# First attention stage of a graph network: GpSimd adds the destination's right row to the last 8 list columns, VectorE to the others

### What does this kernel compute?

```python
def _gatv2_conv(x, src, dst, Wl, bl, Wr, br, att, bias, Hh, Cc):
    s, d = _add_self_loops(src, dst)
    xl = (x @ Wl + bl).reshape(N, Hh, Cc)
    xr = (x @ Wr + br).reshape(N, Hh, Cc)
    e = jax.nn.leaky_relu(xl[s] + xr[d], NEG_SLOPE)
    logits = jnp.einsum('ehc,hc->eh', e, att)
    m = jax.ops.segment_max(logits, d, num_segments=N)
    a = jnp.exp(logits - m[d])
    denom = jax.ops.segment_sum(a, d, num_segments=N)
    a = a / (denom[d] + 1e-16)
    out = jax.ops.segment_sum(xl[s] * a[:, :, None], d, num_segments=N)
    return out.reshape(N, Hh * Cc) + bias
```

### What does the change do?

With 12 heads, GpSimd now waits, after it has issued a tile's gathers, until they have landed and until `at_z` is free, adds the right row to the last 8 columns of the list, counts that in `pool_put`, and waits for it before it goes on to the extra blocks and the next tile. VectorE adds the right row to the other columns (20, 16, 12 or 8 of them), counts the buffer as free as before, and then waits for `pool_put` before it forms the list's logits. The second convolution (1 head) keeps the old order. The right row that GpSimd reads lies in SBUF (`own`), VectorE's copy in PSUM (`own_p`).

```diff
+POOL_COLS = 8
...
+        share = POOL_COLS if heads > 1 else 0
+        pool_put = s.sem("pool_put")
...
+            gathered = [pool.alloc_register(f"pool_gathered{b}_{s.id}") for b in range(2)]
+            for b in range(2):
+                pool.reg_mov(gathered[b], 0)
             pool.wait_ge(nid_in[0], 16)
             own_rows(0)
...
                         pool.memset(G[:, b, LH * j:LH * j + LH, hc:wd], -BIG).then_inc(blank[b], 1)
+                if share:
+                    pool.reg_add(gathered[b], gathered[b], halves * (LH * 16))
+                    wait_count(pool, own_in[b], i * 16 + 16, g["pool_turns"])
+                    wait_count(pool, g_in[b], pool.snap(gathered[b], min_val=1, max_val=T * LB * 16), g["pool_turns"])
+                    wait_count(pool, blank[b], (i + 1) * (2 * (LB // LH - 1)), g["pool_turns"])
+                    wait_count(pool, sum_ready, t + 1, g["pool_turns"])
+                    pool.tensor_tensor(z[:, b, NZ + room - share:NZ + room, :], G[:, b, room - share:room, :],
+                                       free_bcast(own[:, b, 1, :], share, 0), ALU.add).then_inc(pool_put, 1)
+                    wait_count(pool, pool_put, t + 1, g["pool_turns"])
                 extras(pool, prev, nx, gather_extra)
...
                 logits(zb[:, 0:NZ], 0, NZ)
                 wait_count(dve, list_ready, t + 1, g["v_turns"])
                 dve.sem_inc(gi_free[b], 1)
-                st.after(dve.tensor_tensor(zb[:, NZ:slots, :], Gb, free_bcast(own_p, room, 0), ALU.add))
+                st.after(dve.tensor_tensor(zb[:, NZ:slots - share, :], Gb[:, 0:room - share], free_bcast(own_p, room - share, 0),
+                                           ALU.add))
                 dve.sem_inc(g_free[b], 1)
+                if share:
+                    wait_count(dve, pool_put, t + 1, g["v_turns"])
                 logits(zb[:, NZ:slots], NZ, slots)
```

### What does the profiler show before the change?

One profiled execution on the slowest core, in us unless ns is written; L12 is line 12 of the kernel. 1 busy time (PEld: TensorE's weight loads), 2 busy tenths in 40 slices (PEclk: granted clock), 3 DMA queues, 4 the chain that ended last, 5 costly groups with the idle time before them and its releaser, 6 DMA issues. The chain is left out here.

```text
span 5769.6 us, 75200 instructions
## 1 busy us (share of the span) xinstructions
PE 1961.9 (34%) x17102; PEld 1651.9 (29%) x17103; DVE 2976.6 (52%) x4565; ACT 761.8 (13%) x1129; POOL 3022.6 (52%) x3152
## 2 busy tenths in 40 slices
PE   2002111112100536766764488884874000000001
PEld 1001111112100425555652488774721000000001
DVE  9327556677744467888872455553443222222221
ACT  0301111111168101111110000100042000000000
POOL 0246777777610046655523677751001777777774
PEclk9655555555555767888885566676987555555555
DMA  9420000000079433433312333333095322222221
GB/s 400 180 39 6 6 6 6 6 6 6 6 246 327 169 78 77 80 76 75 74 37 50 42 57 57 58 48 150 1 387 195 49 50 54 56 53 50 51 49 33
DMA packets 337560, 489.59 MB, mean 85 GB/s; under 512 B 211855, under 2 KB 243856, under 8 KB 337312
## 3 DMA queue, kind: packets, MB, share of 16 engines
q0 software_dynamic: 114704, 133.17, 14.1%
q1 hardware_dynamic: 205808, 271.17, 13.9%
q10 hardware_dynamic: 16800, 82.74, 3.5%
HBM read 364.55 MB, written 122.29 MB: 84 GB/s over the span
## 5 line engine op out<-in xcount | busy, mean ns | idle before, releaser
L1787 POOL DMA_INDIRECT gathered<-TAB,gat_idx x1024 | 991.9, 969 | 460.1 <-issue 301.9
L928 POOL DMA_INDIRECT PAIR<-pair,pair_at x876 | 865.3, 988 | 333.1 <-issue 332.5
L2308 POOL DMA_INDIRECT e_rows<-FEATURES,e_idx x876 | 840.4, 959 | 272.4 <-issue 266.8
L1853 PE MATMUL banks<-at_z,ident 128*128 128x156 f32 (+1 forms) x4612 | 741.3, 337 | 178.8 <-DVEq L1982 178.6
L1853 PEld LDWEIGHTS banks<-at_z,ident 128*128 128x128 f32 x4612 | 732.9, 241 | 183.6 <-issue 183.5
L2416 DVE TENSOR_TENSOR e_z<-e_rows,e_attr 128x512 f32 x116 | 80.4, 693 | 924.1 <-DMA e_rows<-FEATURES,e_idx 813.5
L2487 PE MATMUL banks<-ident,oxt 128*64 128x128 f32 x25 | 6.8, 419 | 1322.1 <-ACT oxt L2475 1322.1
L832 PE MATMUL banks<-differs,ident_b 128*128 128x32 bf16 (+32 forms) x3175 | 191.8, 228 | 654.2 <-DVEq L686 631.4
L2487 PEld LDWEIGHTS banks<-ident,oxt 128*64 128x64 f32 x25 | 3.3, 157 | 1323.4 <-issue 1322.2
L1821 PE MATMUL banks<-own_thirds,ident_b 128*128 128x468 bf16 (+1 forms) x900 | 269.7, 417 | 313.8 <-ACT at_z L1998 270.0
L832 PEld LDWEIGHTS banks<-differs,ident_b 128*128 128x128 bf16 x3175 | 187.3, 117 | 658.1 <-issue 658.1
(11 more groups left out here) (416 smaller groups left out, 4153.9 us busy)
## 6 DMA issues: line engine op xcount, KB each, us to landing
PAIR<-fill ACTq DMA_DIRECT2D x25, 3200.0 KB, 34.2
rows<-PAIR SPq DMA_DIRECT2D x100, 800.0 KB
prow<-PAIR SPq DMA_DIRECT2D x25, 3200.0 KB
at_codes<-CODES SPq DMA_DIRECT2D x50, 768.0 KB
KEPT<-A SPq DMA_DIRECT2D x25, 800.0 KB, 14.8
A<-KEPT SPq DMA_DIRECT2D x25, 800.0 KB, 22.0
gathered<-TAB,gat_idx POOLq DMA_INDIRECT x1024
PAIR<-pair,pair_at POOLq DMA_INDIRECT x876, 2.1
```

The source lines that it names most:

```text
L928: pool.indirect_dma_start(g["PAIR"], at, pair[:, k, c, :], None, bounds_check=OFF - 1, oob_is_err=False).then_inc(rest_out if j else first ...
L1787: pool.indirect_dma_start(G[:, b, c, :], None, left, at).then_inc(g_in[b], 16)
L1853: mm = pe.matmul(bank(g, 4)[:, 0:wd], g["ident"][:, :], z[:, b, k, :], start=(k == 0), stop=(k == NZ + room - 1))
L2308: pool.indirect_dma_start(G[:, k, c, :], None, table, at).then_inc(g_in[q], 16)
```

### What were the times without the change?

| | |
|---|---|
| time, median of 3 runs | 5764.99 us (5764.12 to 5776.26) |
| the profiled execution: its own time; its span | 5771.4 us; 5769.6 us |
| VectorE (DVE) busy | 2976.6 us, 52% of the span |
| GpSimd (POOL) busy | 3022.6 us, 52% |
| TensorE matmul (PE) busy | 1961.9 us, 34% |
| ScalarE (ACT) busy | 761.8 us, 13% |
| first attention stage, 2300 to 2550 us: DVE, POOL, PE busy | 222.08, 155.38, 168.79 us of 250 |
| the same, 2550 to 2800 us | 222.69, 142.01, 177.99 us of 250 |

### What was predicted before the run?

VectorE was taken to pace the first attention stage, GpSimd its ten widest tiles after the change; 20 us saved in fifteen narrower tiles, less 2 us lost in the wide ones, gave 18 us less: 5747 us, range 5733 to 5770.

### What happened to the run time?

The kernel now needs 0.53% more time.

The kernel became slower: 5797.43 us median of 5 runs (5793.34 to 5804.19), against 5764.99 us (5761.34 to 5776.26) for the kernel before. The ratio is 1.0053, 95% interval 1.0038 to 1.0068. The forecast was 5747 us, with a range from 5733 to 5770 us.

What follows compares the result with a forecast made beforehand.

Steps and rivals of the forecast that it cites:

- VectorE saves 1.36 us a tile: First attention stage, VectorE's list add: 8 columns fewer save 1.36 us a tile, 34 us over 25 tiles.
- GpSimd's add takes 3.1 us: GpSimd's add of 8 list columns per tile: taken as 3.1 us, between bounds of 1.36 and 4.9 us.
- the landing costs 3.2 us: End of each tile's gathers on GpSimd: about 3.2 us from the last gather instruction's end until its data is there.
- waits and counters cost 0.5 us: GpSimd's cycle per tile: 0.5 us for waits and counters, besides gathers, landing and add.
- a buffer's lead eats most of the wide tiles' loss: Ten tiles with 28 and 24 list columns: GpSimd sets the pace, but a buffer's lead leaves only 2 us lost in all.
- the predicted cycle: GpSimd's tile with 24 list columns: 31.75 + 3.2 + 3.1 + 0.5 = 38.6 us, over 36.9 us before.
- the tiles with 20 list columns gain 1.36 us each, GpSimd's add being hidden,: Among the fifteen narrower tiles, GpSimd's add is hidden and VectorE saves 1.36 us each, 20 us over the fifteen.
- the tiles with 16 list columns: Narrowest of the fifteen narrower tiles: GpSimd's add is hidden, VectorE saves 1.36 us in each.
- The rival that had the kernel slower, at 5780 us,: GpSimd's add takes 4.9 us, its cycle 40.4 us, costing about 2.5 us in each of ten tiles; slower: chance 0.14.

### Why was the prediction wrong?

**The main cause.** The change made GpSimd, which feeds the lists, stop at the end of every tile, and GpSimd had less slack than that. After the last gather of a tile it stood 4.09 us in the mean until the data had landed (102.2 us in 25 tiles), added for 2.84 us, and needed another 2.86 us until the next gather (65.7 us in 23 tiles): 9.8 us a tile, where before, in the tiles with 24 list columns, it had 4.7 to 6.4 us of waiting for index lists. So VectorE, though it had 33.5 us less to do, waited 82.2 us for lists instead of 21.8 us, and another 6.0 us for GpSimd's add: 60.4 + 6.0 - 33.5 = 32.9 us, and the stage grew by 31.6 us. Undoing either wait, with the add still on GpSimd, made the stage 42 us shorter (no wait for the landing) or 36 us shorter (the wait for its own add moved behind four gathers); keeping the wait for the landing and giving the add back to VectorE was still slower than the kernel before, by 0.15% (stage 10.4 us longer). With the add on GpSimd and both waits out of the way, the stage was 5.4 us shorter than before. So neither the waits nor the add cost the 31.6 us by themselves; it is their sum in GpSimd's cycle that does.

**That VectorE saves 1.36 us a tile** was right: its busy time fell by 33.5 us, 34 were foreseen.

**That GpSimd's add takes 3.1 us** was near: 2.84 us for 1248 elements of a partition, 2.27 ns an element against VectorE's 1.09. The Trainium skill (GPSIMD Engine Reference, section 3.1) gives 4497 ns for 2048 fp32 elements of the same operation, 2.20 ns each; the trace agrees within 4%.

**That the landing costs 3.2 us** was too low. It was read from the first tile alone, where the wait is 2.94 us with the change too; in the others that end with a gather it is 3.2 to 5.6 us, and 4.7 us in the mean of the tiles with 24 list columns.

**That waits and counters cost 0.5 us** is the term of GpSimd's cycle that failed most; no row stood behind it. After a wait for its own add, GpSimd stood 2.6 to 3.2 us until the next gather (23 tiles; 1.35 us in the one where a gather of the extra block came next). In the kernel before, the next tile's register loads and waits did not show in the rows: in the first tiles, where the index list was already there, gathers follow each other at 0.30 us across tile boundaries too. With the wait moved by four gathers, so that they could run during the add, the gap was 0.16 us. Both terms together made the cycle with 24 list columns about 42.0 us (GpSimd's adds at 2300.19 and 2510.38 us are five tiles apart), not 38.6 us.

**That a buffer's lead eats most of the wide tiles' loss** failed too. By the predicted cycle itself, 38.6 us against 36.9 us, ten tiles would lose 17 us; the forecast took 2 us, and no row gave a reason for it. No lead shows: VectorE waited for its list in each tile from the second to the tenth, 2.0 to 8.7 us, and the ten tiles with 28 and 24 list columns lost 29.9 us.

**That the tiles with 20 list columns gain 1.36 us each, GpSimd's add being hidden,** failed too: their cycle on GpSimd is 36.4 us (its adds at 2546.13 and 2764.50 us are six tiles apart), longer than VectorE's 34.7 us before; they lost 9.4 us. Even by the predicted terms it would not have been hidden in full: 38.6 us less four gathers of 1.25 us is 33.6 us, and VectorE's 34.68 us less 1.36 us is 33.3 us. Only the tiles with 16 list columns went as foreseen: 7.6 us gained, where 1.36 us in each of seven tiles were foreseen.

**The rival that had the kernel slower, at 5780 us,** named the right place, GpSimd's cycle, by the wrong term: it had the add at 4.9 us, which took 2.84 us. That its cycle of 40.4 us and its time were closer than the forecast is luck.

**A second cost, which the change itself did not pay.** With both waits out of the way (GpSimd adds the first 8 columns, which landed long ago, and waits for its add four gathers later) the kernel was only even with the one before (ratio 0.9994, 0.9984 to 1.0003): GpSimd's add now fell beside short VectorE operations with two operands in SBUF, one of 0.31 us took up to 3.6 us, and these operations took 19.5 us longer in all. Letting the add begin only after VectorE's results were formed gave 0.9971 (0.9959 to 0.9983); 14 us of the 34 us that VectorE was spared still do not show in the stage, and why stays open. In the change as made, GpSimd's add ran in 17 of 25 tiles beside VectorE's list add, whose second operand lies in PSUM, and those operations kept their length (3.40 us for 3120 elements with it and without). The Trainium skill (SBUF — State Buffer, section "Who interferes with whom") says the same: a VectorE instruction with two SBUF inputs contends with a GpSimd instruction that reads SBUF, for ports that only one of them holds at a time. The trace agrees: 3.46 us that end 0.17 us after a GpSimd add of 2.82 us. By that section of the Trainium skill the order of issue decides which of the two waits. Here the VectorE instruction, which waited, is on record as started 0.47 us ahead of GpSimd's, and alone it would have been over by then, so the recorded starts do not show when the ports were taken.

### What carries over to other kernels?

Before work is given to an engine that feeds others, its whole cycle is to be counted: what must have landed before the work can start, the work, and the pause until its next instruction, which does not show as long as it is never stopped. Here the work was 2.84 us of 9.8. If the work can take data that landed long ago, and the wait for its end can stand after the next loads are queued, most of the cost goes, as it did here; and work on GpSimd that reads SBUF is then best placed beside VectorE operations that read one operand from PSUM, which here kept their length.

### What did the runs show of the hardware?

- GpSimd's gather instructions follow each other every 1.25 us. After a wait for its own add the next one started 2.6 to 3.2 us after the add's end; with that wait moved behind the next four gathers, about 0.16 us after it.
- The last indirect gather of 128 rows was seen as landed 2.9 to 5.6 us after its instruction ended, when up to 28 had been issued in a row.
- VectorE operations of 0.31 us with both operands in SBUF took up to 3.6 us beside a GpSimd add of 2.84 us; list adds with one operand in PSUM, beside the same add in 17 tiles, kept their length.
